# An attention and mixture-of-experts kernel: other route for the mask, other issuer for the row of maxima, one variance operation, other orders of loads, another bank for the first output projections

### What is the reference?

```python
# x, ctx (32, 128, 256) f32; bias (1, 16, 128, 128); mask (32, 128): 1 hides a key
a = layernorm(x)
q, k, v = heads(a @ q_w.T + q_b), heads(ctx @ k_w.T + k_b), heads(ctx @ v_w.T + v_b)   # 16 heads of 16
attn = where(mask, -inf, q @ k.T * 0.25 + bias)
x = x + tanh(g_xattn) * (softmax(attn) @ v @ o_w.T + o_b)
a = layernorm(x)
out = sum of 2 shared experts: (silu(a @ w1.T) * (a @ w3.T)) @ w2.T                    # 512 hidden
top2, sel = top_k(a @ router_w.T + expert_bias, 2)                                     # of 8 experts
out += sum of softmax(top2) * expert(sel)(a)
return x + tanh(g_ffn) * out
```

### What does the change do?

The mask goes into SBUF as one row for each pair, and from there straight into the stack of keys; before, it went out to a scratch tensor in DRAM and came back. The DMA that puts the row of maxima into the stack of queries is issued by ScalarE behind the copy that makes the row, not by SyncE. SyncE loads a pair's context before it stacks keys, and takes over the late loads of x. Mean and variance of a row of x come from one operation (`bn_aggr`), one for each row of 256 values, where seven short operations did a group of rows. The output projections of the first three pairs write the bank psH, not psP. The low parts of the output weights are made inside the first pair, no longer ahead of it. The first chunks of the shared experts' weights are loaded one a pair, the first two into other buffers. Some steps of the setup change places, and clearing a stack is cut in four.

```diff
 WEIGHTS_ORDER = (1, 0, 2, 3)
 SHARED_AFTER = (12, 15, 18, 21, 24, 27)
-PIECES_IN = ((), (0,), (1,), (2, 3), (4, 5)) + ((),) * 12
+PIECES_IN = ((0,), (1,), (2,), (3,), (4, 5)) + ((),) * 12
 X_CUTS = (0, 2, 4, 8, 16, 24, B)
...
         ident16 = sb("ident16", [P, P], F16)
         stats = sb("stats", [P, B, 6], F32)
-        ln_tmp = sb("ln_tmp", [P, 2, B], F32)
         pad_row = sb("pad_row", [P, 2, RW], F32)
-        mean = sb("mean", [P, B], F32)
+        moments = sb("moments", [P, B, 2], F32)
+        mean = moments[:, :, 0]
+        mrow_raw = sb("mrow_raw", [P, 2 * S], U8)
         rstd = sb("rstd", [P, B], F32)
         var_eps = sb("var_eps", [P, B], F32)
...

         def stage_slot(k):
-            return k % 2 if k < SHARED_CHUNKS else (k - SHARED_CHUNKS) % 3
+            return 3 + k if k < 2 else k % 2 if k < SHARED_CHUNKS else (k - SHARED_CHUNKS) % 3

         def staged(slot):
-            return stage[:, slot, :] if slot < 2 else ysb_flat
+            return stage[:, slot, :] if slot < 2 else ysb_flat if slot == 2 else bq_raw[:, slot - 3, :]

         ysb_flat = arena[:, second // 2:second // 2 + 2 * CHUNK].bitcast(F32)
...
         def stage_turn(k):
             if k < SHARED_CHUNKS:
-                return k // 2 + 1
+                return max(k // 2, 1)
             n = (k - SHARED_CHUNKS) // 3 + 1
             slot = stage_slot(k)
-            return n + ((SHARED_CHUNKS + 1 - slot) // 2 if slot < 2 else 0)
+            return n + (2 if slot < 2 else 0)

         def stage_parts(k):
...
                 prior = w - 2 if w < SHARED_CHUNKS + 2 else w - 3
                 if w < 2:
+                    sp.wait_ge(bq_set, 2)
+                elif w < 4:
                     sp.wait_ge(weights_hi, 4)
                     sp.wait_ge(weights_lo, 4)
...
                 for j, part in enumerate((0, 1, 0)):
                     sp.dma_start(KS[b][HD * j:HD * j + HD], kp_of[n == 1][:, part]).then_inc(ks_in[b], 16)
-                keep = m_scr[2 * n:2 * n + 2, :].rearrange("b t -> (b t)").partition_broadcast(NH)
-                sp.dma_start(KS[b][ROW_MASK:ROW_MASK + 1], keep.unsqueeze(0)).then_inc(ks_in[b], 16)
+                sp.dma_start(KS[b][ROW_MASK:ROW_MASK + 1], mrow16[n:n + 1, :].unsqueeze(1).to_broadcast([1, NH, 2 * S]))\
+                    .then_inc(ks_in[b], 16)

             def stack_queries(n):
...
                     sp.dma_start(QS[b][HD * j:HD * j + HD], qp_of[n == 1][:, part]).then_inc(qs_in[b], 16)

-            def max_row(n, b):
-                sp.wait_ge(mrow_ready, 2 * n + b + 1)
-                sp.dma_start(QS[n % 3][ROW_MAX:ROW_MAX + 1, :, b * S:b * S + S], mrow[0:NH, b, :]).then_inc(m_in[b], 16)
+            def load_x(q):
+                at, end = X_CUTS[q:q + 2]
+                sp.dma_start(xs[:, at:end, :], x[at:end].rearrange("b s d -> s b d")).then_inc(x_in[q], 16)

             def save_rows(n):
...
                 sp.dma_start(dst, src).then_inc(late_const_in, 16)
             sp.wait_ge(setup_dve, 1)
-            sp.dma_start(m_scr, mrow16[0:B, :]).then_inc(mask_out, 16)
-            sp.wait_ge(mask_out, 16)
             stack_keys(0)
             stack_queries(0)
...
             load_bias_t(1)
             load_ctx(2)
-            max_row(0, 0)
             stack_queries(1)
             const_rows_of(2)
+            load_x(3)
+            load_chunk(0)

             for i in range(NPAIR):
-                max_row(i, 1)
-                if i + AHEAD < NPAIR:
-                    stack_keys(i + AHEAD)
                 if i + AHEAD + 1 < NPAIR:
                     load_ctx(i + AHEAD + 1)
                 if i + AHEAD < NPAIR:
+                    stack_keys(i + AHEAD)
                     stack_queries(i + AHEAD)
-                if i + 1 < NPAIR:
-                    max_row(i + 1, 0)
+                if i < 2:
+                    load_x(4 + i)
                 for w in PIECES_IN[i + 1]:
                     load_chunk(w)
...
                 G.memset(pad_row[:, :, D + 1], -1.0).then_inc(zeroed, 1)

+            def clear_stack(b):
+                for t in (KS[b], QS[b]):
+                    for part in range(4):
+                        G.memset(flat(t).bitcast(F32)[:, bass.ts(part, HID)], 0.0).then_inc(cleared_rest, 1)
+
             G.memset(ident16[:, :], 0.0).then_inc(idents, 1)
             pool.wait_ge(idents, 3)
...
                     act.wait_ge(m_in[b], 16 * n)
                 A.activation(mrow[0:NH, b, :], psT[0:NH, 0:S], ACT.Copy, scale=-1.0).then_inc(mrow_ready, 1)
+                act.wait_ge(mrow_ready, 2 * n + b + 1)
+                act.dma_start(QS[n % 3][ROW_MAX:ROW_MAX + 1, :, b * S:b * S + S], mrow[0:NH, b, :]).then_inc(m_in[b], 16)

             def set_bias(i, n):
...
             take_roots(2, 2, 2)
             normalise(1)
+            keys_high(1)
+            xn_high(1)
+            bias_q_high(1)
             values_high(0)
-            keys_high(1)
-            bias_q_high(1)
-            xn_high(1)
             take_roots(3, 4, 4)
             queries_high(1)
...
                     values_high(j - 1)
                 exponential(i, 0)
-                if i < 2:
-                    load_x(3 + 2 * i)
-                if i == 1:
-                    take_roots(4, 8, 8)
                 if i == 3:
                     take_roots(5, 16, 8)
...
                     keys_high(j)
                 exponential(i, 2)
-                if j + 1 < NPAIR:
+                if j + 1 < NPAIR and i != 1:
                     normalise(j + 1)
                 if fill:
...
                 if j < NPAIR:
                     queries_high(j)
+                if i == 1:
+                    take_roots(4, 8, 8)
                 exponential(i, 4)
                 if r >= 0:
...
                     fill_gate(fill[2])
                 exponential(i, 5)
-                if i == 0:
-                    load_x(4)
                 if i + 1 < NPAIR:
                     max_row(i + 1, 0)
...
                     context_high(j + 1)
                 exponential(i, 6)
+                if i == 1:
+                    normalise(j + 1)
                 if r >= 0:
                     rows_high(r, psT)
...
                 elif n:
                     pe.wait_ge(vl_ready, n)
-                if n > AHEAD:
+                if n >= AHEAD + EARLY:
                     pe.wait_ge(x1_ready, 2 * (n - AHEAD))
                 for b in range(2):
...
                     pe.wait_ge(vl_ready, AHEAD)
                 elif n + 1 < EARLY:
-                    pe.wait_ge(onl_ready, n)
+                    pe.wait_ge(x1_ready, 2 * n)
                 elif n + 1 < NPAIR:
                     pe.wait_ge(mrow_ready, 2 * n + 4)
...
                 if n == 0:
                     pe.wait_ge(weights_lo, 4)
-                if n + 1 + AHEAD < NPAIR:
+                if n + 1 < EARLY:
+                    pass
+                elif n + 1 + AHEAD < NPAIR:
                     pe.wait_ge(ql_ready, 2 * (n + 2 + AHEAD))
                 else:
...
                     for c in range(C):
                         for a, w in ((onh, awh), (onl, awh), (onh, awl)):
-                            last = mm(psP[:, bass.ts(b, D)], a[:, b * C + c, :], w[:, 3, c, :],
+                            last = mm(bank_o(n)[:, bass.ts(b, D)], a[:, b * C + c, :], w[:, 3, c, :],
                                       start=(c == 0 and a is onh and w is awh),
                                       stop=(c == C - 1 and w is awl))
...
             pe.wait_ge(setup_dve, 4)
             pe.wait_ge(const_rows, 3)
-            project_v(0)
             pe.wait_ge(xl_ready, 1)
             transpose_xn(1)
+            project_v(0)
             project_q(1)
             for k in range(NQ):
...
             def ln_variances(at, count, factor):
                 a = slice(at, at + count)
-                mu, d, m2 = mean[:, a], ln_tmp[:, 0, a], ln_tmp[:, 1, a]
-                ln_link(V.tensor_tensor(mu, stats[:, a, 1], stats[:, a, 4], ALU.add),
-                        V.tensor_tensor(d, stats[:, a, 1], stats[:, a, 4], ALU.subtract),
-                        V.tensor_tensor(m2, stats[:, a, 2], stats[:, a, 5], ALU.add))
-                ln_link(V.tensor_scalar(mu, mu, 0.5, None, ALU.mult), V.tensor_tensor(d, d, d, ALU.mult))
-                ln_link(V.scalar_tensor_tensor(out=m2, in0=d, scalar=D / 4, in1=m2, op0=ALU.mult, op1=ALU.add))
-                V.tensor_scalar(var_eps[:, a], m2, factor / D, factor * EPS, ALU.mult, ALU.add).then_inc(ln_var, 1)
+                ln_link(*[V.bn_aggr(moments[:, j, :], stats[:, j, :]) for j in range(at, at + count)])
+                V.tensor_scalar(var_eps[:, a], moments[:, a, 1], factor, factor * EPS, ALU.mult, ALU.add).then_inc(ln_var, 1)

             def ln_scales(n, at, count):
...
                 dve.wait_ge(xb_ready, 2 * n + 2)
                 for b in range(2):
-                    V.scalar_tensor_tensor(out=xs[:, 2 * n + b, :], in0=psP[:, bass.ts(b, D)], scalar=gates[:, 0:1],
```

(49 more changed lines are left out.)

### What does the profiler show before the change?

How to read it: one execution, slowest core, us unless ns; L and a number is a source line. 1 busy time by engine, 2 the same in 40 slices (tenths; PEclk the granted TensorE clock), 3 DMA queues, 4 the chain that set the end, 5 groups by cost and what they waited for, 6 DMA issues and landing times.

```text
span 892.1 us, 24101 instructions
## 1 busy us (share of the span) xinstructions
PE 816.0 (91%) x8883; PEld 710.4 (80%) x8884; DVE 561.0 (63%) x1245; ACT 467.5 (52%) x888; POOL 414.1 (46%) x429
## 2 busy tenths in 40 slices
PE   4678778999999999988999999999999999999993
PEld 3567667888888888886888888899999999999862
DVE  6677877878877787775886566554444444444431
ACT  5568868788888888773233333323233233233241
POOL 6345445656656565662057773023443343343332
PEclk9989999999999999999999999999999999999997
DMA  7663353443433343123058766724433433433332
GB/s 208 153 164 91 98 148 97 110 109 109 106 82 102 100 109 89 34 74 109 12 167 251 249 214 201 231 59 69 64 60 66 70 54 65 71 54 64 55 54 24
DMA packets 72197, 94.78 MB, mean 106 GB/s; under 512 B 8720, under 2 KB 62576, under 8 KB 72112
## 3 DMA queue, kind: packets, MB, share of 16 engines
q1 hardware_dynamic: 51536, 59.62, 25.1%
q0 software_dynamic: 16096, 28.75, 15.2%
q10 hardware_dynamic: 4480, 5.24, 1.9%
HBM read 43.68 MB, written 37.13 MB: 91 GB/s over the span
## 4 chain that ended last, share of the span: by engine, by line
PE 69%; DVE 11%; issue 6%; ACT 6%; DMA 5%; POOL 2%; SPq 1%; ACTq 0%; DVEq 0%; POOLq 0%
PE bank L1522 9%; PE bank L1523 9%; PE bank L1524 9%; PE bank L1571 5%; PE bank L1573 5%; PE bank L1574 5%; PE bank L1131 3%; DVE arena L1712 2%; PE bank L1491 2%; PE bank L1183 2%; DMA arena<-xrows 2%; PE bank L1208 2%; PE bank L1321 2%; PE bank L1322 2%; PE bank L1323 2%
## 5 line engine op out<-in xcount | busy, mean ns | idle before, releaser
L1522 PE MATMUL bank<-arena 128*128 128x256 f16 x800 | 218.1, 273 | 0.0
L1523 PE MATMUL bank<-arena 128*128 128x256 f16 x800 | 218.1, 273 | 0.0
L1524 PE MATMUL bank<-arena 128*128 128x256 f16 x800 | 218.1, 273 | 0.0
L787 POOL DMA_INDIRECT out<-arena x71 | 111.0, 1564 | 228.5 <-ACT arena L1074 170.1
L665 POOL TENSOR_TENSOR arena<-arena 128x512 f16<-128x512 f32 x128 | 133.0, 1041 | 107.4 <-ACT arena L889 106.9
L2015 DVE TENSOR_TENSOR arena<-arena,bank 128x512 f32<-128x512 f32 x107 | 73.6, 688 | 156.2 <-PE bank L1524 137.4
L1092 ACT ACTIVATE arena<-bank 128x512 f32<-128x512 f32 x107 | 63.8, 597 | 189.2 <-PE bank L1524 183.3
L1712 DVE TENSOR_REDUCE arena<-bank 128x4 f32<-128x512 f32 x128 | 87.8, 688 | 65.1 <-PE bank L1183 64.4
L1571 PE MATMUL bank<-arena 128*128 (+1 forms) x400 | 109.1, 273 | 1.7 <-DVE arena L2022 1.7
L1573 PE MATMUL bank<-arena 128*128 (+1 forms) x400 | 109.0, 273 | 0.0
L1574 PE MATMUL bank<-arena 128*128 (+1 forms) x400 | 109.0, 273 | 0.0
(11 more groups left out here) (218 smaller groups left out, 2007.4 us busy)
## 6 DMA issues: line engine op xcount, KB each, us to landing
arena<-arena SPq DMA_DIRECT2D x96, 128.0 KB, 3.6
stage<-wall SPq DMA_DIRECT2D x22, 512.0 KB, 4.6
xslots<-pad_row POOLq DMA_DIRECT2D x10, 1040.0 KB, 5.4
arena<-xslots SPq DMA_DIRECT2D x32, 260.0 KB, 3.2
arena<-xrows SPq DMA_DIRECT2D x25, 256.0 KB, 4.4
arena<-ctxT SPq DMA_DIRECT2D x16, 256.0 KB, 3.1
xrows<-arena SPq DMA_DIRECT2D x16, 256.0 KB, 3.1
arena<-wall SPq DMA_DIRECT2D x8, 512.0 KB, 4.8
```

The lines of the kernel that those rows point to most:

```text
L787: G.indirect_dma_start(out, bass.IndirectOffsetOnAxis(ap=tile_id[:, t, w:w + 1], axis=0), ysb[p][:, w, :], None, compute_op=ALU.add).then_ ...
L1522: mm(o, hi, xh[1 + p][:, c, :], start=(c == 0), stop=False)
L1523: mm(o, hi, xl[1 + p][:, c, :], start=False, stop=False)
L1524: last = mm(o, lo, xh[1 + p][:, c, :], start=False, stop=(c == C - 1))
```

### How fast was the old version?

| | before |
|---|---|
| median of 3 runs, us | 894.26 (892.82 to 897.89) |
| time of the profiled execution, us | 893.87 |
| its span, us | 892.1 |
| busy TensorE / VectorE / ScalarE / GpSimd, us | 816.0 / 561.0 / 467.5 / 414.1 |
| granted TensorE clock, mean | 0.98 |

### What was predicted before the run?

TensorE, about 96% busy from 160 to 360 us, bounds the kernel, so gains come from the start. 1.7 + 2 + 3 + 1.7 - 1.5 = 6.9 us, from 894.3 to 887.4 us, range 881 to 893.

### What happened to the run time?

Change in run time: +0.59%.

With the change the kernel takes 900.97 us (median of 20 runs, 895.26 to 907.52), against 894.93 us (20 runs, 892.34 to 904.56) for the kernel before: the ratio is 1.0059, with a 95% interval of 1.0033 to 1.0085. It is slower by 0.6%, where 0.8% less was forecast. The profiled execution took 897.72 us, against 893.87 before, so it shows 3.85 of the 6 us; where the rest lies, experiment 5 tells. Runs more than 1.5% above the fastest of the same kernel are left out of every comparison.

What follows compares the result with a forecast made beforehand.

Steps and rivals of the forecast that it cites:

- the cost of that issue: ScalarE's wait and issue for each row of maxima, about 0.27 + 0.4 us, would cost TensorE 1 to 2 us.
- The way to the other side: In busy pairs, ScalarE's 32 times 0.67 us delay exponentials; half, 10 us, reaches TensorE: 897 us; slower 0.07.
- the mask's trip: At the start, SyncE no longer holds the first keys for the mask's DRAM trip; scores start 1.7 us earlier.
- the output weights made later: At 34 us, VectorE no longer delays the maximum by making low parts of output weights; 2 us won.
- the row and the context load: In pair 1, near 47 to 57 us, neither stands behind SyncE's stacks any more; about 3 us won.
- the other bank: Early output projections in another bank remove three waits for queries' low parts, 3.5 us; half won, 1.7 us.
- the variance operation: In the setup, one operation per row costs about what six short ones for a group did; no cost counted.

Runs made afterwards that it cites:

- experiment 5: Kernel after, with GpSimd's clearing of the second stacks held until the second variance operation, of the third until the first clamp: median 896.75 us, ratio 1.0002.

### Why was the prediction wrong?

**The main cause.** The kernel became slower because ScalarE now issues the DMA of the row of maxima itself, ahead of work that TensorE waits for. With this part alone taken back the kernel took 886.34 us, against 900.97 with the whole change and 894.93 before; with this part alone added to the kernel before it took 904.97 us against 894.83. With the issue kept on ScalarE, but the second row's moved behind the copy of the score bias in pairs 4 to 14, it took 884.77 us. In the profiled spans the account is: 892.1 us before, 8.8 less by the other parts of the change (883.3), and 12.5 more by ScalarE's issue (895.8). The rest of the 6 us between the medians goes with a stall at 14 us that comes in some executions and in neither of these, told below.

**The step that failed** was the cost of that issue, 1 to 2 us in the sum. I had the cost on ScalarE about right (0.27 + 0.4 us; the bias copy starts 0.69 us later), and then took 1 to 2 us for the whole kernel, because ScalarE idles over 3 us in a pair. That reads an average where a place was asked for. The issue stands directly ahead of the copy of the next pair's score bias, and there TensorE already waited for ScalarE, 0.77 us in pair 7; ScalarE's idle time lies elsewhere and can't be spent there. So the delay went through to TensorE in full: a steady pair grew from 22.77 to 23.49 us.

The measured cost is 14.6 us by the medians, which also hold the stall at 14 us in different shares; 12.5 us of it stand between the two profiled spans (895.8 and 883.3). By the first exponentials of the pairs in these two executions it falls in three parts, 13.0 us by pair 15:

- 1.6 us by pair 4. Here the step missed a second thing, the order of the transfers. With SyncE no longer waiting for the row, its load of 1024 KB of x went out 2.2 us ahead of ScalarE's row in pair 1; the row landed 5.7 us behind its issue, not 1.8, and TensorE stood 2.62 us for it. The pair took 3.0 us longer, which took back the 1.9 us won by its start.
- 3.2 us in pair 4. There the profile after also has TensorE at a granted clock of 0.50 (its lower level, 1.2 GHz) for 6.8 us, 5.4 of them in this pair. How the delay and the clock share the 3.2 us isn't settled.
- 8.2 us in the nine pairs from 5 to 13: 0.7 us in seven of them, 1.1 in pair 5 and 2.0 in pair 9, where the granted clock fell to 0.50 for 3.4 us. Pair 14 lost nothing.

The way to the other side that I named, half of 32 times 0.67 us, or 10 us of ScalarE's wait and issue reaching TensorE, was the right mechanism, with a chance of 0.07 for a slower kernel. But it put the loss in the crowded pairs at the start, and two thirds of it came in the steady ones.

**The gains were right in sum.** The forecast gave 1.7 us for the mask's trip, 2 for the output weights made later, 3 for the row and the context load that no longer stand behind the stacks, and 1.7 for the other bank: 8.4 us. By pair 4 the profiled execution after was 8.7 us ahead, with a part of the new cost already paid; with the rows issued by SyncE it was 10.3 us ahead, and its whole span 8.8 us shorter. One by one the terms fit less well, so part of the agreement is luck. The first maximum came at 23.88 us, against 25.61 before, which is the 1.7 us; but with SyncE issuing the rows it came at 25.46, for a reason that stays open. Pair 0 then shrank from 23.61 to 18.15 us, 5.5 where 2 + 3 was forecast, and pairs 1 to 3 gave 5.0 us, where only the bank's 1.7 was. The third of these terms is seen best in ScalarE's context copy in pair 0, which had waited 4.89 us for its load, and now began at 46.83 us:

```profile
45.94 0.25 ACT L875 ACTIVATE arena<-bank 16x128 f16<-16x128 f32 x1
46.22 0.51 ACTq L877 DMA_DIRECT2D arena<-arena  x1
46.83 0.63 ACT L827 ACTIVATE arena<-arena 128x512 f16<-128x512 f32 x1 [0.64 <-ACT arena L875]
```

It waits for no load, only for the issue ahead of it, so the load came in time. The row itself did not need ScalarE: with SyncE issuing it, pair 1 started 5.3 of the 7.3 us earlier, and pair 2 was already ahead of the kernel after (71.31 against 72.39 us). The bank's 1.7 us weren't resolved: with the output projections back in psP the kernel took 903.78 us, and the intervals overlap.

**A step that I passed over** was the variance operation, which I put at no cost because one such operation for each row lasts about as long as the six short ones did for a group. A short VectorE operation can be held by GpSimd. At 14 us GpSimd clears stacks, and an operation on two values in each partition, which now closes the variance, took 0.52 us in the profiled execution after, and 7.68 us in two variants that differ from it only later in the kernel. With the memsets held until that operation was done, the runs lay between 895.05 and 897.97 us, and the upper half of those after, up to 907.5 us, was gone. By the medians that is 4.2 of the 6 us by which the kernel exceeds the one before; the two profiled executions leave 2.2 for it, and single executions scatter by as much as the difference. The kernel before pays something of the kind too (a short operation of 1.51 us at 13.78, and four of its 20 runs over 901 us). Whether bn_aggr or the clearing in four parts made it more frequent wasn't tried.

### What carries over to other kernels?

When a compute engine itself issues the DMA of what it has just written, it pays the end of its own last operation and the issue, here 0.69 us, at the place in its order where they stand. Ask which engine waits for the next instruction behind it, not how much the engine idles in a pair: moved behind one copy, the same issue cost nothing that showed in the steady pairs. Ask too what the engine that issued it before will now send sooner: here a load of 1024 KB went ahead of a row of 4 KB. And when two versions of a kernel scatter by more than they differ, look in several profiles for a short operation that took long.

### What did the runs show of the hardware?

- VectorE's clamp of 128 x 16 (float32, a `tensor_scalar` in SBUF) didn't finish while a GpSimd subtraction that had begun first was under way: it took 0.88 us when it began 0.20 us behind a GpSimd subtraction of 1.05 us, and 0.17 us when it began first. With GpSimd held until the clamp was done, a steady pair went from 22.76 to 22.08 us, and the kernel took 881.81 us, not 886.34. This fits the exclusive port pair of VectorE and GpSimd that the Trainium skill describes (SBUF — State Buffer, section "Who interferes with whom"): a VectorE operation in one of its two-port modes, which a `tensor_scalar` can enter, and a GpSimd one don't share it, and whichever issues first has it for its whole instruction while the other blocks. The profile doesn't name the mode; the times agree: 221.13 + 1.05 = 222.18, and the clamp ended at 221.33 + 0.88 = 222.21 us.
- The wait isn't always for one instruction. Behind back-to-back memsets it lasted 7.68 us, through 16 of them, and ended with the last; in three others, with the same code at this place, it lasted 0.52 or 0.53 us. It is a draw that moves the whole kernel: the first exponential came 6.0 and 6.2 us later than before in the two executions that had it, and 1.0 us earlier in the one after that hadn't.
- An issue by ScalarE can run beside an operation of its own, as before the change at 47 us (the two rows below), but not if it waits for that operation: after the change a copy of 0.25 us is followed by 0.53 us of issue, with nothing of ScalarE's between. The rows' trip needs that wait, as the copy writes what the DMA reads.

```profile
47.16 0.60 ACT L879 ACTIVATE bank<-arena 128x512 f32<-128x512 f32 x1
47.17 0.43 ACTq L800 DMA_DIRECT2D xs<-x  x1
```

- A lower clock can come behind a longer wait. In the steady pairs 6 to 13 TensorE's granted clock fell to 0.50 in only three of the eight executions, once each and for 3.4 us, and all three have the issue ahead of the bias copy. It began 0.8 to 1.0 us behind the end of a wait of 1.65 or 1.66 us for that copy (in the one after from 248.4 us), though only behind one of four such waits in each. That pair took 26.08 us after, and pair 11 took 24.81, where before both took 24.07. With the rows issued by ScalarE in the kernel before, where these waits were 1.5 us at most, and in the other executions, the clock didn't fall there.
